# Turning t with VectorE's 32x32 blocks instead of with products, and mirrored first-layer weights

**Profile.** One profiled execution on the slowest core, in us unless ns is written; L12 is line 12 of the kernel. 1 busy time (PEld: TensorE's weight loads), 2 busy tenths in 40 slices (PEclk: granted clock), 3 DMA queues, 4 the chain that ended last, 5 costly groups with the idle time before them and its releaser, 6 DMA issues.

```text
span 615.3 us, 10817 instructions
## 1 busy us (share of the span) xinstructions
PE 587.3 (95%) x4726; PEld 226.5 (37%) x4726; DVE 342.6 (56%) x430; ACT 143.3 (23%) x272; POOL 108.4 (18%) x126
## 2 busy tenths in 40 slices
PE   9989999999999999999999999999999999977794
PEld 6433333333333333333333334454433334222232
DVE  3987666668857667886666783736540003500026
ACT  2015150511506042150604316424100001000001
POOL 3007060330706122050502305010000000000000
PEclk9999999999999999999999999999999999999998
DMA  8999977949777794978869597799999999999993
GB/s 304 387 375 350 332 270 281 386 157 389 266 283 287 264 387 172 374 262 287 308 236 389 197 351 271 263 391 404 399 423 422 421 420 422 422 420 422 414 386 118
DMA packets 77400, 204.80 MB, mean 333 GB/s; under 512 B 4127, under 2 KB 6687, under 8 KB 68137
## 3 DMA queue, kind: packets, MB, share of 16 engines
q1 hardware_dynamic: 76288, 203.27, 87.3%
q10 hardware_dynamic: 1064, 0.84, 0.4%
HBM read 202.79 MB, written 1.31 MB: 332 GB/s over the span
## 4 chain that ended last, share of the span: by engine, by line
PE 79%; DMA 14%; SPq 3%; DVE 2%; ACT 1%; issue 0%; DVEq 0%
PE psum L827 32%; PE psum L932 23%; PE psum L1012 14%; DMA turned<-in_adj_dram 7%; PE psum L940 5%; DMA slot<-in_adj_dram 4%; SPq L286 3%; DMA last_slot<-in_adj_dram 2%; PE psum L869 2%; PE psum L1032 1%; PE psum L891 1%; PE psum L990 1%; PE psum L903 1%; SPq L290 0%; DVE slot L648 0%
## 5 line engine op out<-in xcount | busy, mean ns | idle before, releaser
L642 DVE STREAM_TRANSPOSE slot<-slot 128x2048 f32<-128x2048 f32 x80 | 178.1, 2281 | 75.9 <-PE psum L827 75.9
L827 PE MATMUL psum<-slot,E 128*64 128x512 f32 x800 | 180.0, 597 | 1.2 <-DMA slot<-in_adj_dram 0.8
L932 PE MATMUL psum<-slot,T 32*64 32x512 f32 x2560 | 142.5, 590 | 0.5 <-DVE T L626 0.5
L395 POOL COPY turned<-last_slot 32x1024 f32<-32x1024 f32 x80 | 84.4, 1055 | 273.2 <-DVE last_slot L642 268.9
L1012 PE MATMUL psum<-slot,E 128*64 128x512 f32 x480 | 105.9, 594 | 10.8 <-DMA slot<-in_adj_dram 10.8
L827 PEld LDWEIGHTS psum<-slot,E 128*64 128x64 f32 x800 | 54.4, 137 | 113.7 <-issue 109.6
L446 ACT ACTIVATE turned<-last_slot 32x1024 f32<-32x1024 f32 x80 | 84.3, 1054 | 40.7 <-DVE last_slot L642 38.9
L932 PEld LDWEIGHTS psum<-slot,T 32*64 32x64 f32 x2560 | 54.4, 132 | 85.8 <-issue 81.0
L768 DVE TENSOR_TENSOR T<-psum,dinv 128x256 f32<-128x256 f32 x10 | 4.2, 425 | 134.0 <-PE psum L1032 133.4
L437 ACT ACTIVATE T<-T 32x256 f32<-32x256 f32 x60 | 24.8, 414 | 210.0 <-DVE T L626 208.8
L1012 PEld LDWEIGHTS psum<-slot,E 128*64 128x64 f32 x480 | 35.1, 137 | 78.6 <-issue 78.4
(11 more groups left out here) (107 smaller groups left out, 266.9 us busy)
## 6 DMA issues: line engine op xcount, KB each, us to landing
slot<-in_adj_dram SPq DMA_DIRECT2D x152, 1024.0 KB, 14.2
last_slot<-in_adj_dram SPq DMA_DIRECT2D x30, 1024.0 KB, 7.6
turned<-in_adj_dram SPq DMA_DIRECT2D x9, 1024.0 KB, 16.2
X<-in_x_dram SPq DMA_DIRECT2D x5, 256.0 KB, 4.1
turned<-in_adj_dram SPq DMA_DIRECT2D x2, 512.0 KB, 12.1
out_dram<-T ACTq DMA_DIRECT2D x6, 128.0 KB, 7.0
out_dram<-T SPq DMA_DIRECT2D x4, 128.0 KB, 1.8
beta_b<-in_L_gnn_ln_beta_dram SPq DMA_DIRECT2D x1, 32.0 KB, 11.3
```

Of the source, the lines that this page charges most:

```text
L395: nc.gpsimd.tensor_copy(turned[c * Q32:(c + 1) * Q32, a].rearrange("p h k j r -> p (h k j) r"), last_blocks[a * Q32:(a + 1) * Q32, :, c, : ...
L642: v.transpose(parts, parts).then_inc(chunk_cut, 1)
L827: return mm(acc[half[b % 2], :], E[:, b, :], view[:, b % CB, :], start=(b < 2), stop=(b >= NB - 2))
L932: last = mm(acc[half[h], a, :], T[step % 2][rows_a, jb, d, :], slot[step % 2][rows_a, h:NF:2, :, cols], start=step == 0 and jb == 0 and d ...
```

**Timings so far.**

| | us |
|---|---|
| time, median of 3 runs | 618.32 (618.21 to 619.15) |
| the profiled execution's own time | 617.02 |
| its span | 615.3 |
| PE busy | 587.3 (95%) |
| PE weight loads busy | 226.5 (37%) |
| DVE busy | 342.6 (56%) |
| ACT busy | 143.3 (23%) |
| POOL busy | 108.4 (18%) |

**Computes.**

```python
def _L0_gnn_ref(ego_embeddings, adj, W_u, diag_u, par_u, W_i, diag_i, par_i, ln_gamma, ln_beta):
    ...
    u = par_u[0] * par_u[1] * (diag_u[:, None] * ego_u @ W_u) + ego_u
    i = par_i[0] * par_i[1] * (diag_i[:, None] * ego_i @ W_i) + ego_i
    e = jnp.concatenate([u, i], axis=0)
    h = adj @ (adj.T @ e)
    mu = jnp.mean(h, axis=-1, keepdims=True)
    var = jnp.var(h, axis=-1, keepdims=True)
    out = (h - mu) * jax.lax.rsqrt(var + LN_EPS) * ln_gamma + ln_beta + res
    return out

def _L1_gnn_ref(x, adj, W, b):
    deg = adj.sum(axis=0) + 1.0
    dinv = jnp.where(deg > 0, jax.lax.rsqrt(deg), 0.0)
    xw = x @ W
    z = dinv[:, None] * xw
    out = dinv[:, None] * (adj.T @ z + z) + b
    return jax.nn.relu(out)

x = _layernorm(x + _L0_gnn_ref(x, adj, ...))
x = _layernorm(x + _L1_gnn_ref(x, adj, W, b))
```

**Patch.**

- `turn_t` on TensorE and its constant `fold_t` go. ScalarE copies the upper half of t out of PSUM (two pieces of 256 columns), VectorE adds the lower half and transposes the sum in 32x32 blocks in SBUF, and the 32x32 blocks are then copied into T: for the first 256 columns 8 copies by VectorE and 6 by ScalarE, for the other 256 columns 14 by ScalarE. Before, VectorE copied one full width and six quarters of T, ScalarE six.
- TensorE's first `h_group` of a step waits for all 14 copies of the first half; its third group waits for those of the second half.
- The degrees are copied by GpSimd, four small copies a step.
- The first-layer weights are multiplied by a reflection in place of the centring, so that 63 features hold all that the centred rows need and column 63 is free; one product of 128x128 in step 0 turns the normalisation's centring matrix to the same basis. GpSimd makes the reflection with more small operations at the start.

```diff
-ACT_COPIES = [(a, d) for d in range(1, 4) for a in range(4) if (a + d) % 2]
-DVE_COPIES = [(a, d) for d in range(1, 4) for a in range(4) if (a + d) % 2 == 0]
+COPIES = [(a, f, d, n) for f in range(2) for a in range(4) for d, n in ((0, 4 - a), (4 - a, a)) if n]
+DVE_COPIES, ACT_COPIES = COPIES[0:8], COPIES[8:14]
+HW = JW // 2
...
+        t_sum = turn[0][half[0], :]
+        t_rows = t_sum.rearrange("p (b c f) -> p b c f", c=4, f=Q32)
...
+        def t_part(i, a, f, d, n):
+
+            c = (a + d) % 4
+            return t_rows[f * Q32:(f + 1) * Q32, i * JB // 2:(i + 1) * JB // 2, c:c + n, 0:Q32 - f]
+
+        def T_part(step, i, a, f, d, n):
+
+            return T[step % 2][a * Q32:(a + 1) * Q32, i * JB // 2:(i + 1) * JB // 2, d:d + n,
+                               f * Q32:(f + 1) * Q32 - f]
...
             link(nc.gpsimd.memset(WM[:, 1, :], 0.0))
-            for h in half:
-                link(nc.gpsimd.memset(WM[h, 1, h], -1.0 / F))
-            put(WM[:, 1, :], 1.0 - 1.0 / F, [[-1, P]], 0).then_inc(centre_ready, 1)
+            for i, h in enumerate(half):
+                link(nc.gpsimd.memset(WM[h, 1, h], -1.0 / (F - SIDE)))
+                link(nc.gpsimd.memset(WM[h, 1, (i + 1) * F - 1:(i + 1) * F], 1.0 / SIDE))
+            link(put(WM[:, 1, :], 1.0 - 1.0 / (F - SIDE), [[-1, P]], 0))
+            for i, h in enumerate(half):
+                put(WM[:, 1, h], 1.0 / SIDE, [[0, F]], -((i + 1) * F - 1)).then_inc(mirror_ready, 1)
+                pool.wait_ge(mirror_ready, i + 1)
...
             for step in range(NJ):
+                pool.wait_ge(t_turned, 2 * (step + 1))
+                for a in range(4):
+                    nc.gpsimd.tensor_copy(deg[a * Q32:(a + 1) * Q32, step * JB:(step + 1) * JB],
+                                          t_rows[Q32:F, :, a, Q32 - 1]).then_inc(deg_ready, 1)
+                    pool.wait_ge(deg_ready, 4 * step + a + 1)
...
+            def copy_t(step):
+
+                act.wait_ge(t_done, step + 1)
...
+                for i in range(2):
+                    cols = slice(i * HW, (i + 1) * HW)
+                    nc.scalar.activation(t_sum[:, cols], t_acc[half[1], cols], ACT.Copy).then_inc(t_half_copied, 1)
+
             def spread_T(step):
 
-                act.wait_ge(t_ready, 2 * step + 1)
-                for a, d in ACT_COPIES:
-                    c = (a + d) % 4
-                    nc.scalar.activation(T[step % 2][a * Q32:(a + 1) * Q32, :, d, :],
-                                         T[step % 2][c * Q32:(c + 1) * Q32, :, 0, :], ACT.Copy).then_inc(spread_act, 1)
+                for i, copied in enumerate((ACT_COPIES, COPIES)):
+                    act.wait_ge(t_turned, 2 * step + i + 1)
+                    for part in copied:
+                        nc.scalar.activation(T_part(step, i, *part), t_part(i, *part), ACT.Copy).then_inc(spread_act, 1)
...
             for step in range(NJ):
+                copy_t(step)
                 spread_T(step)
                 move(step)
...
-            def copy_tT(step):
-
-                dve.wait_ge(t_done, step + 1)
-                v.tensor_copy(turn[0][:, :], t_acc[:, :]).then_inc(tT_ready, 1)
-
-            def copy_t(step, i):
-
-                dve.wait_ge(t_turned, step + 1)
-                v.tensor_copy(T[i][:, :, 0, :], t_turn[:, :, 0:F]).then_inc(t_ready, 1)
-                v.tensor_copy(deg[:, step * JB:(step + 1) * JB], t_turn[:, :, F]).then_inc(t_ready, 1)
-                dve.wait_ge(t_ready, 2 * step + 1)
-                for a, d in DVE_COPIES:
-                    c = (a + d) % 4
-                    v.tensor_copy(T[i][a * Q32:(a + 1) * Q32, :, d, :],
-                                  T[i][c * Q32:(c + 1) * Q32, :, 0, :]).then_inc(spread_dve, 1)
+            def turn_t(step, i):
+
+                cols = t_sum[:, i * HW:(i + 1) * HW]
+                parts = cols.rearrange("p (c r) -> p c r", r=Q32)
+                if i == 0:
+                    dve.wait_ge(t_done, step + 1)
+                dve.wait_ge(t_half_copied, 2 * step + i + 1)
+                v.tensor_tensor(cols, t_acc[half[0], i * HW:(i + 1) * HW], cols, ALU.add).then_inc(t_summed, 1)
+                dve.wait_ge(t_summed, 2 * step + i + 1)
+                v.transpose(parts, parts).then_inc(t_turned, 1)
+
+            def spread_t(step):
+
+                dve.wait_ge(t_turned, 2 * step + 1)
+                for part in DVE_COPIES:
+                    v.tensor_copy(T_part(step, 0, *part), t_part(0, *part)).then_inc(spread_dve, 1)
...
-                copy_tT(step)
-                copy_t(step, step % 2)
+                turn_t(step, 0)
+                spread_t(step)
+                turn_t(step, 1)
                 for q in range(NF, NQ):
                     cut_chunk(step * NQ + q)
+                if step == 0:
+                    mirror_norm()
...
-            def turn_t(step):
-
-                pe.wait_ge(tT_ready, step + 1)
-                for jb in range(JB):
-                    last = mm(t_turn[:, jb, :], turn[0][:, jb * P:(jb + 1) * P], fold_t[:, :], start=True, stop=True)
-                last.then_inc(t_turned, 1)
-
-            turn_t(0)
...
-                    if jb == 0 and d > 0:
-                        pe.wait_ge(spread_act, step * len(ACT_COPIES) + 2 * d)
-                        pe.wait_ge(spread_dve, step * len(DVE_COPIES) + 2 * d)
...
-                pe.wait_ge(t_ready, step * 2 + 1)
+                acts = len(ACT_COPIES) + len(COPIES)
+                pe.wait_ge(spread_dve, (step + 1) * len(DVE_COPIES))
+                pe.wait_ge(spread_act, step * acts + len(ACT_COPIES))
...
                 h_group(step, 1)
+                if step == 0:
+                    pe.wait_ge(gamma_ready, 1)
+                    mm(mirrored, WM[:, 1, :], centre[:, :], start=True, stop=True).then_inc(norm_mirrored, 1)
                 if not final:
+                    pe.wait_ge(t_summed, 2 * (step + 1))
                     t_pairs(step + 1, 0, HS // 2)
+                pe.wait_ge(spread_act, (step + 1) * acts)
                 h_group(step, 2)
...
-                h_last(step, 0)
-                turn_t(step + 1)
-                for jb in range(1, JB):
+                for jb in range(JB):
                     last = h_last(step, jb)
```

More of the change, by code:

```diff
@@ L19 @@
 Q32 = 32
+SIDE = 8
 NF = 8
@@ L106, in build @@
         fold = sb("fold", [P, F])
-        fold_t = sb("fold_t", [P, F + 1])
         beta_b = sb("beta_b", [P, F])
@@ L134, in build @@
         t_acc = bank[5]
-        t_turn = bank[6][:, 0:JB * (F + 1)].rearrange("p (b f) -> p b f", f=F + 1)
+        mirrored = bank[7][:, 0:P]
         h_turn = [bank[5 + i].rearrange("p (b f) -> p b f", f=F) for i in range(2)]
@@ L150, in build @@
         weights_loaded = [sem(f"weights_loaded{i}") for i in range(3)]
-        weights_centred = sem("weights_centred")
+        weights_mirrored = sem("weights_mirrored")
+        mirror_ready = sem("mirror_ready")
         centre_ready = sem("centre_ready")
@@ L184, in build @@
         t_done = sem("t_done")
-        tT_ready = sem("tT_ready")
+        t_half_copied = sem("t_half_copied")
+        t_summed = sem("t_summed")
         t_turned = sem("t_turned")
-        t_ready = sem("t_ready")
+        deg_ready = sem("deg_ready")
+        norm_mirrored = sem("norm_mirrored")
         deg_turned = sem("deg_turned")
@@ L364, in _ @@
             link(nc.gpsimd.memset(WM[:, 1, :], 0.0))
-            for h in half:
-                link(nc.gpsimd.memset(WM[h, 1, h], -1.0 / F))
-            put(WM[:, 1, :], 1.0 - 1.0 / F, [[-1, P]], 0).then_inc(centre_ready, 1)
+            for i, h in enumerate(half):
[5 more added lines that the diff above has]
+                pool.wait_ge(mirror_ready, i + 1)
             nc.gpsimd.memset(eps_col[:, :], EPS).then_inc(eps_ready, 1)
             nc.gpsimd.memset(E[:, :, F - 1:F], 1.0).then_inc(ones_ready, 1)
-            pool.wait_ge(centre_ready, 1)
-            nc.gpsimd.tensor_copy(centre[:, :], WM[:, 1, :]).then_inc(centre_ready, 1)
+            nc.gpsimd.memset(T[0][:, :, :, F - 1:F], 0.0).then_inc(ones_ready, 1)
+            link(nc.gpsimd.memset(centre[:, :], 0.0))
+            for h in half:
+                link(nc.gpsimd.memset(centre[h, h], -1.0 / F))
+            put(centre[:, :], 1.0 - 1.0 / F, [[-1, P]], 0).then_inc(centre_ready, 1)
             link(nc.gpsimd.memset(pairs[:, :], 0.0))
@@ L379, in _ @@
             put(fold[:, :], 1.0, [[-1, F]], -F).then_inc(fold_ready, 1)
[L380 to L386, removed]
+            pool.wait_ge(fold_ready, 1)
             pool.wait_ge(consts_loaded, 16 * 4)
@@ L430, in _ @@
                 nc.scalar.activation(xT[g % 2], x_turn[g % 2], ACT.Copy).then_inc(xT_ready, 1)
-            def spread_T(step):
-                act.wait_ge(t_ready, 2 * step + 1)
-                for a, d in ACT_COPIES:
-                    c = (a + d) % 4
-                    nc.scalar.activation(T[step % 2][a * Q32:(a + 1) * Q32, :, d, :],
```

(77 more changed lines are left out.)

**Effect.** The kernel now needs 1.5% less time.

| | before | after |
|---|---|---|
| time, median | 618.61 us (4 runs, 618.21 to 619.15) | 608.74 us (4 runs, 608.10 to 610.65) |
| ratio to before | | 0.9854, 95% interval 0.9840 to 0.9868 |
| the profiled execution's own time | 617.02 us | 609.20 us |
| its span | 615.3 us | 607.4 us |

The changed kernel is faster by 9.9 us by the medians and by 7.8 us between the two profiled executions. The forecast was 612.6 us with a range down to 609.8, so the gain was larger than the range allowed for. When both kernels were run again beside each other, the medians were 617.94 and 609.78 us, ratio 0.9861 (0.9840 to 0.9881), 8.2 us.

A forecast was written before the change was run, and what follows sets the result against it. TensorE bounds the first pass, the DMA engines the second. Nine steps gain 7.2 us, less 1.1 in step 0 and 0.4 for the mirrored product and GpSimd's start: net 5.7, so 612.6 us, range 609.8 to 617.0.

The forecast's parts named there:

- what bounds it, and that the saving arrives: First pass bound by TensorE, second by DMA engines; second-pass loads wait for TensorE, so first-pass savings arrive at the end.
- ScalarE's further copies and GpSimd's degrees: ScalarE's further 14 copies and GpSimd's copies of the degrees were to end before their users come.
- the gain of 0.8 us in each step: Nine steps: turn of 1.10 us leaves TensorE, next products reached 0.1 to 0.4 us late; about 0.8 each, 7.2 together.
- the new chain of 3.5 us: ScalarE copy, VectorE add, transpose, handoffs and copies into T: 3.5 us, behind 3.4 us of `h_last` products.
- The small copies, side by side: End of the chain, into T: ScalarE's six (768 elements) beside VectorE's eight (1280), about 2.0 us each.
- the handoffs between the engines: Waits between ScalarE and VectorE within the new chain, estimated at 0.3 us.
- the transpose: VectorE's transpose in the chain: an eighth of a 2.28 us transpose with its fixed cost, 0.35 us.
- the forecast's worry: Chain of 3.5 us outlasting its 3.4 us cover, so TensorE reaches the next products 0.1 to 0.4 us late.
- the loss in step 0: Step 0 has nothing to cover the chain: products start 3.5 us after the copy, before 2.4, a loss of 1.1.
- the mirrored product and the longer start: The mirrored product and the longer start on GpSimd were to cost 0.4 us together.
- the 5.7 us of the forecast: Net gain for the whole kernel after the losses, giving 612.6 us.
- The strongest way to the other side: Many small copies near full fixed cost plus slower handoffs: chain 4.8 us, TensorE idle 1.4 us a step, about 623; slower 0.07.

The follow-up runs named there:

- Two further kernels: The changed kernel with four unread products put back in each of nine steps (620.48 us), and with three more VectorE copies per step in the chain (618.43 us).

**Why the forecast was right in its direction and too small.**

**The main cause.** The change takes 8 to 10 us out of the kernel (618.61 to 608.74 us, ratio 0.9854, and 8.2 us when both were run again) because TensorE bounds the first pass over adj, and the turn of t (adj.T @ e for the 512 columns of a step, which must come to stand with its columns on the partitions) was TensorE's work, put between its other products nine times. The step shrank from 36.20 to 35.01 us, 1.19 us for each turn and 10.7 us for nine. With four products of the same shape put back in that place in the changed kernel, for nobody to wait for or read, the step was 36.19 us again and the time 620.48 us. So it was the time of the products, and not the handshake around them. With the turn by products put back and the mirrored weights kept, the step was 36.20 us and the time that of before (ratio 1.0008, interval 0.9993 to 1.0023).

**Right: what bounds it, and that the saving arrives.** The forecast was that TensorE bounds the first pass and that the second pass, bound by the DMA engines, would only start earlier. From the first load of the second pass to the end it was 222.70 us before and 223.22 us after. Right too was that ScalarE's further copies and GpSimd's degrees end before they are needed: outside step 0 the products do not stand still for them.

**Failed: the gain of 0.8 us in each step.** This is the step of the forecast that failed. It priced the turn at 1.10 us and took some 0.3 us off, because the new chain of 3.5 us on ScalarE and VectorE would outlast the 3.4 us of products that hide it, so that TensorE would reach the next products 0.1 to 0.4 us late. That wait did not come: the chain took 3.14 us (109.69 to 112.83 us in the trace), and TensorE's products stood still for it in none of the nine steps. Two of its terms were too large. The small copies, side by side, took 1.74 us and not 2.0, and the handoffs between the engines took under 0.2 us and not 0.3; the transpose, with 0.44 us for 0.35, was too small. The 2.0 us lay, without a working of its own, between a price by elements (1.2 us for ScalarE's six copies and 1.4 for VectorE's eight, from 414 and 284 ns for a copy of 256 elements) and a price by number (2.5 and 2.3 us); measured were 1.55 and 1.74 us, and ScalarE's six hold 744 elements, not the 768 of the forecast. The turn itself was worth 1.19 us and not 1.10. The 1.10 us is the stretch of its group in the trace; that the other 0.09 us is the switch to products of another shape and back is likely, but no run shows it alone. Nine times (1.19 - 0.8) is 3.5 us.

How near the forecast's worry was is shown by three more VectorE copies in the chain: 0.94 us was added, a step became 0.84 us longer (35.84 us), and the kernel was at 618.43 us, with all of the gain gone. The reserve is about 0.1 us.

The Trainium skill, "VectorE: DVE Perf Modes", in its section on the TRN2 errata, states that operations of VectorE and ScalarE with SBUF sources pay a fixed extra cost for each instruction. The trace agrees that a part of the duration is fixed: of ScalarE's copies into T, those of 62 elements took 245 ns and those of 248 elements 409 ns, 1.7 times as long for four times the elements. The durations can't simply be added, though: six such copies in a row, of 245 to 348 ns each, took 1.55 us, 0.26 us each.

**Mis-sized: the loss in step 0.** The forecast put 1.5 us there, 1.1 us for the chain that nothing covers and 0.4 us for the mirrored product and the longer start. The longer chain cost 0.82 us and the product 0.42 us; the start on GpSimd cost nothing that the traces show, since the first t waits for a load in all of them. What the forecast did not have was the clock: TensorE stood still for 3.29 us, and afterwards its granted clock was at the lower of its two levels (mean 0.52 in the 3 us that follow), so the first 64 products took 8.75 us in place of 7.12. In the kernel before, the wait was broken up by the products of the turn themselves (0.88 us idle, 1.1 us of products, 0.52 us idle), and the clock stayed at 1.00. With six products that nobody reads in that gap, the products took 7.05 us, the clock stayed at 1.00 and the stretch from the first t to the second fell by 1.73 us. The time was 608.69 us against 609.78 us beside it, a difference that is not clear of the spread; the trace shows the effect and the time does not contradict it. In all, step 0 lost 2.87 us.

The Trainium skill, "TensorE: Matmul & The Clock Gate", in the section "HAM oscillation — how this bites in real kernels", says that waits of TensorE let its clock fall back, so that the work after them starts at the reduced rate. The trace agrees: 1.63 us were lost behind one gap of 3.29 us, and nothing where the gap was filled.

**The sum, and what was luck.** By the two traces, nine turns give 10.7 us, step 0 takes 2.9 us, the first t came 0.55 us earlier and the second pass took 0.5 us more: 7.9 us. Only the first two belong to the change. In the profiles of all eight kernels and repeats the steps of one kernel agree within 0.01 us, while the t of step 0 was ready (its first copy began) anywhere between 37.3 and 39.7 us and the time from the first load of the second pass to the end between 222.7 and 224.0 us; the second profile of the changed kernel had 38.63 and 222.7 us. So the change is worth 7.8 to 7.9 us by the traces, against the 5.7 us of the forecast: 3.5 us more in the nine steps and 1.4 us less in step 0. Taken from the 618.32 us that the forecast started from, that is about 610.5 us, inside its range. Between the medians it was 9.9 us at first and 8.2 us the second time. The 2 us that the first comparison shows beyond the traces, which put the time below the range, are likely chance: 23 runs of the kernel before went from 616.48 to 620.65 us, and its profiled execution, with 617.02 us, was among its quicker ones. Their cause stays open.

**The strongest way to the other side** was a chain of 4.8 us that would leave TensorE idle for 1.4 us in each step. The handoffs between the engines turned out short instead: ScalarE and VectorE begin 0.03 to 0.11 us after the operation that they wait for ends, and the copies did not cost a full one each.

**What to carry to other kernels.**

Where one engine is busy without a gap, work that moves off it saves its full time (here 1.19 us for a group whose own stretch is 1.10 us), as long as the replacement on the other engines ends before the covering work does. Compare the two lengths to a tenth of a microsecond, and price a row of small copies by the stretch of such a row, not by the duration of one times their number. Look separately at the first step, where nothing covers the new chain. There a wait of TensorE can cost the wait itself and then 1.6 us for products at the lower clock behind it, as the gap of 3.29 us did here; a few products without a reader prevented that.

**What the runs showed of the hardware that was not expected.**

- A gap of 3.29 us in TensorE's work was followed by products at the lower clock in both profiles of the changed kernel: the 64 products behind it took 8.75 and 8.76 us, against 7.12 in the kernel before and 7.05 with the gap filled. Two further kernels had the same, 8.67 us behind 3.29 us and 8.76 us behind 4.23 us. Gaps of 0.88 and 0.52 us with 1.1 us of products between them had no such price.
- Seven products with 64 output partitions in the same half of a PSUM bank took 6.1 us, 0.87 us each; six that alternate between the halves were issued over 2.6 us, 0.43 us each. The Trainium skill, "TensorEngine Tiling (Array Packing)", in the section "When to Use Tiling", states that a left operand with a free dimension of 64 allows two-fold column tiling. The trace agrees with that factor of two, with 0.87 against 0.43 us.
- VectorE transposed 64x256 float32 values in 32x32 blocks in 0.44 us and 128x2048 values in 2.28 us. If what is not fixed goes by the columns, about 0.17 us of each is fixed (an estimate from these two).
